# A kernel of eight transformer sub-layers on eight cores: TensorE repeats an identity product at twenty places ahead of its next step

## The chip, the cores and the metric

One Trainium2 chip, the kernel on all 8 of its cores. The metric is the device time in microseconds of the slowest core; the time before is the median of three runs. Each core has a TensorE (PE; matmuls into PSUM, its weight loads shown apart as PEld), a VectorE (DVE), a ScalarE (ACT), a GpSimd (POOL) and a SyncE (SP) that issues the transfers. They run their own instruction lists and wait for one another on semaphores.

## The reference

The input x is (2, 512, 128), a context is (2, 77, 128). Eight sub-layers are added to x one after the other, each on a layer norm of x:

```
x = x + _L0_xattn_ref(_layernorm(x, axis=-1), ctx_1024, ctx_1024, mask_Bx1x1xS2_ik0, L0_xattn_fc_w, L0_xattn_fc_b)
x = x + _L0_ffn_ref(_layernorm(x, axis=-1), L0_ffn_W1, L0_ffn_b1, L0_ffn_W2, L0_ffn_b2)
x = x + _L1_xattn_ref(...)
x = x + _L1_ffn_ref(...)
x = x + _L2_xattn_ref(...)
x = x + _L2_ffn_ref(...)
x = x + _L3_xattn_ref(...)
x = x + _L3_ffn_ref(...)
```

L0 is an attention over the context and a feed-forward with ternary weights; L1 an attention over the context with 16 heads of 64 and a feed-forward with weights and activations rounded to four bits in blocks of 16; L2 an attention over the context and then a whole transformer of four layers, each with causal self-attention (16 heads, 4 key groups) and eight experts of which each token uses two; L3 an attention over the context without projections and a mixture of eight experts. That four-layer transformer takes most of the time.

## The kernel before

A core works on a batch element with its 512 tokens as four tiles of 128, in two halves (h = 0, 1) of two tiles; in the last transformer layer each core keeps only its own 128 tokens (`OWN_HALF`). All cores run the same instruction list.

The order of the work is written out by hand. `transformer_steps()` gives each step a name, a key and a slot in time; sorted by slot they are the list `STEPS`, and every engine walks it and issues its own part of each step. The names that matter here: `ln_features(s, h)` transposes the layer-normed tokens of sub-layer s; `turn2(t, r)` transposes the softmax of the 16-head attention; `input3(h)` and `turn3(t)` transpose the rounded activations of the four-bit feed-forward; `context_rows(4, t)` and `maxima(4, h)` compute the row maxima of the third context attention. In the transformer a sweep i is one key group and one query tile of a layer, listed in `SWEEPS`: `rows(i, pair)` computes scores for the row maxima, which DVE reduces (`negmax`, line 2182), `block` computes score blocks again with the keys on the partitions, `values` multiplies the exponentials with the values (line 1369), and `turn(i)` transposes the sweep's normalised output (line 1377), for which it waits for DVE (`attn_out`, line 2193). A layer's first-half and second-half sweeps lie around the experts (`up`, `gate`, `down`; lines 1427 and 1034 to 1036). `features(l, w, h)` transposes the normed tokens and `project(l, g, h, j)` computes keys, queries and values. Sweeps 10, 26 and 42 hold the same place in layers 0, 1 and 2. Behind `STEPS` stand the last layer's experts on the core's own tokens, then the steps of L3 (`own_features`, the turn of `probs3`, experts of L3).

PSUM has eight banks. Banks 4 and 7 are "spare": the steps in `SPARE_USERS` (`ln_features`, `maxima`, `context_turn`, `stage_out`, `query2`, `values2`, `features`, `project`, `wo`, `route` and some more) take them in turn, and `take_spare` waits, by `wait_read`, until the reader of the user two turns back is done:

```
                n = TURN[part, key] - 2
                if n >= 0:
                    reader, by = reader_of(*users[n])
                    pe.wait_ge(read_signal[reader], number(reader, *by))
```

`ident_bf` is a 128x128 identity in bf16. Two lines of the kernel before multiply with it as the weights and 512 columns moving, in the last layer: line 1320 (with `own_rows`) and line 1342 (with `own_blocks`), to add a mask to scores.

Of the kernel before, what the change touches and what calls it, by code (L numbers as in the profile page):

```python
# [16 lines left out]
P = 128  # L17
# [395 lines left out]
for part, key in STEPS:  # L413
    group = GROUP.get(part, part)
    counts[group] = NUMBER[part, key] = counts.get(group, 0) + 1
BY_NUMBER = {(part, n): key for (part, key), n in NUMBER.items()}

READER = {"ln_features": "x_low", "maxima": "maxima_out", "context_turn": "context_features", "stage_out": "add",
          "ternary_up": "relu", "query2": "query2_out", "values2": "values2_out", "input3": "input3_out",
          "turn3": "turn3_out", "keys_values4": "keys_values4_out", "query4": "query4_low", "mean": "mean_scale",  # L420
# [4 lines left out]
IN_WIDE = ("context_scores", "spread", "keys2", "values_of2", "turn2", "gate3", "up3", "weights3")  # L425

SPARE_USERS = [(part, key) for part, key in STEPS if part in READER and part not in IN_WIDE]
WIDE_USERS = [(part, key) for part, key in STEPS if part in IN_WIDE]
TURN = {step: n for users in (SPARE_USERS, WIDE_USERS) for n, step in enumerate(users)}

# [5 lines left out]
def reader_of(part, key):  # L436
    return ("values_out", key[0:3]) if part == "project" and key[3] == VALUES else (READER[part], key)


def number(part, *key):  # L440
    return NUMBER[part, key]
# [12 lines left out]
def spare_bank(part, *key):  # L454
    return (4, 7)[TURN[part, key] % 2]


def wide_bank(part, *key):
    return (3, 5)[TURN[part, key] % 2]
# [31 lines left out]
def transformer_program(nc, a, out):  # L491
    with ExitStack() as ctx:
        def sb(name, shape, dt=F32):
            return ctx.enter_context(nc.sbuf_tensor(name, shape, dt))
# [6 lines left out]
        bank = [psum[:, i, :] for i in range(8)]  # L501
# [15 lines left out]
        ident_bf = sb("ident_bf", [P, P], BF16)  # L517
# [497 lines left out]
        def _(pe):  # L1015
            def wait_read(users, part, key):

                n = TURN[part, key] - 2
                if n >= 0:
                    reader, by = reader_of(*users[n])  # L1020
                    pe.wait_ge(read_signal[reader], number(reader, *by))

            def take_spare(part, key, n):

                wait_read(SPARE_USERS, part, key)
                return bank[spare_bank(part, *key)][:, 0:n]

            def take_wide(part, key):
                wait_read(WIDE_USERS, part, key)
                return bank[wide_bank(part, *key)]  # L1030
# [7 lines left out]
            def ln_features(s, h):  # L1038

                to = take_spare("ln_features", (s, h), HS)  # L1040
                pe.wait_ge(xn_ready, number("ln_norm", s, h))
                for i, t in enumerate(half_tiles(h)):
                    mm = pe.transpose(to[:, tok(i)], xn[:, t, :], ident[:, :])
                mm.then_inc(features_full, 1)
# [35 lines left out]
            def maxima(s, h):  # L1080

                to = take_spare("maxima", (s, h), HS)
                pe.wait_ge(ctx_max, number("context_max", s, half_tiles(h)[-1]))
                for i in range(TPH):
                    mm = pe.transpose(to[0:BIAS_ROWS, tok(i)], negmax_at[:, i, :], ident[:, :])
                mm.then_inc(maxima_full, 1)
# [28 lines left out]
            def context_turn(s, h):  # L1115
                to = take_spare("context_turn", (s, h), HS)
                pe.wait_ge(ctx_normed, number("context_normal", s, h))
                for t in range(TPH):
                    mm = pe.transpose(to[:, tok(t)], ctx_out[:, h, t, :], ident[:, :])
                mm.then_inc(ctx_turned, 1)  # L1120
# [337 lines left out]
                down(base + NE - 1)  # L1458

            pe.wait_ge(consts_pool, 1)  # L1460
            for part, key in STEPS:
                if part == "ln_features":
                    ln_features(*key)
                elif part == "spread":
# [13 lines left out]
                elif part == "mean":  # L1478

                    to = take_spare("mean", (), 2)  # L1480
# [3 lines left out]
                elif part == "turn_max3":  # L1484
                    to = take_spare("turn_max3", (), P)
                    pe.wait_ge(weights_dve, number("absolute_max3"))
                    pe.transpose(to[0:3, :], wmax[:, :], ident[:, :]).then_inc(max3_full, 1)
                elif part == "spread_max3":
                    to = take_spare("spread_max3", (), 3)
# [53 lines left out]
            own_experts(0, 2, lambda e: stream[:, e, :], loaded2)  # L1543

            def own_features(k):
                pe.wait_ge(own_xn, k)
                pe.transpose(bank[7][:, 0:P], xn[:, OWN, :], ident[:, :]).then_inc(own_tp, 1)


            own_features(1)  # L1550
            pe.wait_ge(own_xT, 1)
            pe.matmul(bank[0][:, 0:SC], xnT[:, own_cols], ctxT[:, :], start=True, stop=True).then_inc(products3, 1)
            pe.wait_ge(shifts3, NORMED3)
            pe.transpose(bank[3][0:SC, 0:P], probs3[:, :], ident[:, :]).then_inc(products3, 1)
            pe.wait_ge(probs_exp3, COPIED3)
            pe.matmul(bank[5][:, 0:P], probs3T[:, :], ctxR[:, :], start=True, stop=True).then_inc(products3, 1)
            own_features(2)
            pe.wait_ge(own_xT, 2)
            pe.matmul(bank[7][:, 0:NE], xnT[:, own_cols], router3[:, :], start=True, stop=True).then_inc(products3, 1)
# [954 lines left out]
```

## Time and profile before

| | |
|---|---|
| median of 3 runs | 833.7 us (833.39 to 834.9) |
| the profiled execution's own time | 834.16 us |
| span of its slowest core (5) | 832.4 us |
| spans of the eight cores | 824.5 to 832.4 us |
| mean granted TensorE clock, by core | 0.881 to 0.890 |
| TensorE busy | 687.4 us, 83% |
| VectorE, ScalarE, GpSimd busy | 63%, 42%, 33% |

The profile shows one execution on its slowest core. A row of instructions gives start, length, engine, line, operation, output and inputs, shapes and count, and in brackets how long its engine had been idle before it and what ended that. "PEclk" is the clock that TensorE was granted, as a share of full speed; for a stretch it is a mean of times at 1.2 and at 2.4 GHz. The lengths of matmuls overlap, since they are pipelined.

### The profile page before, as it was taken

How to read it: one execution, taken by the hardware profiler on the slowest of the kernel's cores; microseconds unless marked ns; L12 is line 12 of the kernel's file. 1: busy time of each engine (PE TensorE's matmuls, PEld its weight loads, DVE VectorE, ACT ScalarE, POOL GpSimd, SP SyncE). 2: the span in 40 equal slices, each digit the busy share in tenths (PEclk: the TensorE clock that was granted, in tenths of full speed). 3: DMA queues.
4: the chain of work that ended last, by engine and by line, in shares of the span. 5: the costliest groups of instructions: out<-in, count | busy, mean ns of one | idle time of the engine just before them, and what ended most of it. 6: DMA issues, size and time to landing. Idle time of an engine off the chain costs nothing.

```text
span 832.4 us, 13608 instructions; the slowest of 8 cores (824.5 to 832.4 us)
## 1 busy us (share of the span) xinstructions
PE 687.4 (83%) x4675; PEld 615.8 (74%) x4675; DVE 526.4 (63%) x1445; ACT 351.3 (42%) x743; POOL 273.3 (33%) x388
## 2 busy tenths in 40 slices
PE   4978597266769789899999889999979989589858
PEld 2867475145758778798999779899978879367747
DVE  4453856773686596766578885675987645662453
ACT  2312354121445465555455564444555523353221
POOL 6222632111464055455202653450145320441000
PEclk9967599557789899799999897999999999689869
DMA  7200000002050000000041000001300003500004
GB/s 213 66 1 1 0 2 0 1 0 83 1 174 4 1 23 13 12 1 2 27 133 32 23 12 1 1 26 58 97 22 12 13 26 96 208 1 1 2 0 156
DMA packets 13277, 32.15 MB, mean 39 GB/s; under 512 B 2917, under 2 KB 6143, under 8 KB 13082
## 3 DMA queue, kind: packets, MB, share of 16 engines
q1 hardware_dynamic: 13210, 31.28, 11.9%
q8 instruction: 39, 0.64, 0.3%
q14 instruction: 28, 0.23, 0.1%
HBM read 31.21 MB, written 0.07 MB: 38 GB/s over the span
## 4 chain that ended last, share of the span: by engine, by line
PE 60%; DVE 18%; issue 9%; POOL 6%; ACT 5%; DMA 1%; SPq 0%; POOLq 0%; DVEq 0%; ACTq 0%
PE psum L1369 10%; PE psum L1034 4%; PE psum L1427 4%; PE psum L1035 3%; PE psum L1036 3%; PE psum L1387 3%; PE psum L1312 3%; PE psum L1347 3%; PE psum L1340 3%; DVE q_parts L2170 2%; DVE negmax L2182 2%; PE psum L1453 2%; PE psum L1111 2%; POOL rot_cos L985 2%; POOL rot_sin L984 2%
## 5 line engine op out<-in xcount | busy, mean ns | idle before, releaser
L1369 PEld LDWEIGHTS psum<-v_ones,probs_block 128*128 128x128 f32 x1088 | 148.8, 201 | 11.7 <-issue 0.8
L1369 PE MATMUL psum<-v_ones,probs_block 128*128 128x65 f32 x1088 | 143.0, 278 | 0.0
L1691 ACT ACTIVATE probs_block<-psum 128x512 f32<-128x512 f32 x136 | 81.1, 599 | 108.1 <-PE psum L1347 106.7
L2182 DVE TENSOR_REDUCE negmax<-psum 128x2 f32<-128x1024 f32 (+3 forms) x104 | 88.0, 849 | 33.4 <-PE psum L1322 12.6
L997 POOL TENSOR_TENSOR q_shift<-ident,negmax 64x256 fp32r<-64x256 f32 x104 | 67.7, 651 | 112.7 <-issue 57.1
L984 POOL TENSOR_TENSOR rot_sin<-rot_sin,rope 128x256 f32<-128x256 f32 x80 | 61.1, 764 | 98.0 <-DVE rot_sin L2155 96.9
L1312 PE MATMUL psum<-k_high,q_parts 128*128 128x512 f32 (+3 forms) x208 | 59.4, 369 | 12.5 <-DVE negmax L2182 7.8
L2170 DVE TENSOR_TENSOR q_parts<-rot_cos,q_parts 64x256 fp32r<-64x256 f32 (+1 forms) x112 | 60.0, 536 | 13.2 <-ACT q_parts L1683 11.2
L985 POOL TENSOR_TENSOR rot_cos<-rot_cos,rot_sin 128x256 f32<-128x256 f32 (+1 forms) x88 | 64.4, 732 | 6.9
L1340 PE MATMUL psum<-q_parts,k_high 128*128 128x512 f32 x136 | 63.8, 469 | 2.9 <-DVE y L2227 2.9
L1347 PE MATMUL psum<-q_shift,k_low 128*128 128x512 f32 x136 | 59.9, 440 | 4.7 <-POOL q_shift L997 4.7
L1682 ACT CAST q_shift<-rot_cos 64x256 fp32r<-64x256 f32 (+1 forms) x112 | 43.7, 390 | 39.8 <-POOL rot_cos L985 38.4
L1034 PE MATMUL psum<-x_high,w_high 128*128 128x256 f32 x192 | 58.5, 305 | 0.6 <-issue 0.6
L977 POOL TENSOR_TENSOR rstd<-var_eps,half_power 128x2 f32<-128x2 f32 (+1 forms) x16 | 11.1, 691 | 142.9 <-DVE var_eps L2060 142.9
L1035 PE MATMUL psum<-x_high,w_low 128*128 128x256 f32 x192 | 54.9, 286 | 0.0
L1036 PE MATMUL psum<-x_low,w_high 128*128 128x256 f32 x192 | 54.7, 285 | 0.0
L1427 PE MATMUL psum<-stream,hmo 128*128 128x128 f32 x384 | 51.8, 278 | 1.6 <-DVE hmo L2218 1.6
L2154 DVE TENSOR_TENSOR rot_cos<-psum,rope 128x256 f32<-128x256 f32 x80 | 33.5, 419 | 26.3 <-PE psum L1036 25.6
L1793 ACT ACTIVATE sil<-psum 128x512 f32<-128x512 f32 x48 | 28.7, 598 | 47.5 <-PE psum L1036 45.3
L1427 PEld LDWEIGHTS psum<-stream,hmo 128*128 128x128 f32 x384 | 46.7, 191 | 2.7 <-DVE hmo L2218 2.6
L1312 PEld LDWEIGHTS psum<-k_high,q_parts 128*128 128x128 f32 x208 | 34.0, 204 | 17.3 <-issue 9.9
L2218 DVE TENSOR_TENSOR hmo<-psum,sil 128x512 f32<-128x512 f32 x48 | 32.9, 686 | 20.6 <-ACT sil L1793 18.1
(367 smaller groups left out, 1632.2 us busy)
## 6 DMA issues: line engine op xcount, KB each, us to landing
stream<-in_expert_w SPq DMA_DIRECT2D x32, 384.0 KB, 3.2
stream<-in_expert_w SPq DMA_DIRECT2D x8, 768.0 KB, 5.9
aw<-in_attn_w SPq DMA_DIRECT2D x16, 224.0 KB, 2.5
wo_sb<-in_wo SPq DMA_DIRECT2D x4, 512.0 KB, 3.6
rope<-in_rope SPq DMA_DIRECT2D x1, 1024.0 KB, 5.3
nv_space<-in_nvw SPq DMA_DIRECT2D x1, 768.0 KB, 11.2
work<-in_l1wq SPq DMA_DIRECT2D x1, 512.0 KB
work<-in_l1wk SPq DMA_DIRECT2D x1, 512.0 KB
```

Source lines behind the costliest of these rows:

```text
L984: link(pool.tensor_tensor(to_s, to_s, angle, ALU.mult))
L985: pool.tensor_tensor(to_c, to_c, to_s, ALU.add).then_inc(rope_done, 1)
L1034: pe.matmul(to, w[0], x_high[:, cols], start=True, stop=False)
L1035: pe.matmul(to, w[1], x_high[:, cols], start=False, stop=False)
L1036: return pe.matmul(to, w[0], x_low[:, cols], start=False, stop=True)
L1312: pe.matmul(to, q_parts[:, g, 2 * pair + e, query_cols_in_half(l, qt)], k_high[:, g, 0:n], start=e == 0 or not pair_in_bank(i), stop=False)
L1340: pe.matmul(to, k_high[:, g, tok(kb)], q, start=True, stop=False)
L1347: pe.matmul(to, k_low[:, g, tok(kb)], q_shift[:, g, :, query_cols_in_half(l, qt)], start=False, stop=True).then_inc(block_full, 1)
L1369: mm = pe.matmul(bank[5 + i % 2][:, h * VC:(h + 1) * VC], probs_block[:, b % PBUFS, tok(h)], v_ones[:, g, kb, :], start=first and h == 0, ...
L1427: mm = pe.matmul(bank[output_bank(l, h, e, n)][:, tok(t)], hmo[:, n % 2, c * HS + t * P:c * HS + (t + 1) * P], stream[:, e, 2 * FF2 + c * ...
L1691: nc.scalar.activation(probs_block[:, b % PBUFS, :], bank[2 + b % SBUFS], ACT.Exp).then_inc(block_exp, 1)
L2182: nc.vector.tensor_reduce(negmax[:, i % 3, 2 * pair:2 * pair + 2], scores, AX.X, ALU.max, negate=True).then_inc(max_done, 1)
```

## The change

`FILL` names twenty places: eighteen steps of `STEPS` and two behind them, with a number for each. Before the step TensorE waits for the reader of the spare bank that the next spare user will take (which may be this step or a later one), and then repeats, so many times, a matmul of the identity with itself, four copies side by side (512 columns, bf16), into that bank. Nobody reads the result; the next user overwrites it. At the two places behind `STEPS` the bank is 4, without a wait. The numbers add up to 183 matmuls. Everything else is unchanged, on all engines.

```
+FILL = {
+    ("rows", 41, 1): 4, ("turn2", 0, 0): 25, ("turn", 24): 5, ("own_features", 1): 13, ("features", 2, 0, 0): 6,
+    ("ln_features", 2, 0): 14, ("rows", 8, 1): 6, ("input3", 1): 7, ("context_rows", 4, 1): 8, ("rows", 0, 0): 5,
+    ("features", 3, 0, 1): 11, ("project", 0, 0, 0, 0): 3, ("project", 3, 1, 2, 1): 3, ("rows", 25, 1): 7,
+    ("features", 3, 1, 2): 4, ("turn3", 1): 32, ("maxima", 4, 0): 4, ("turn", 26): 16, ("turn", 10): 3,
+    ("turn_probs3",): 7,
+}
...
+SPARE_TURNS = set(SPARE_USERS)
...
+            def keep_busy(n, to):
+
+                for _ in range(n):
+                    pe.matmul(to, ident_bf[:, :], ident_bf[:, :].unsqueeze(1).broadcast_to([P, 4, P]), start=True, stop=True)
+
+            def fill(part, key, taken):
+
+                n = FILL.get((part,) + key, 0)
+                if n and taken < len(SPARE_USERS):
+                    wait_read(SPARE_USERS, *SPARE_USERS[taken])
+                    keep_busy(n, bank[spare_bank(SPARE_USERS[taken][0], *SPARE_USERS[taken][1])])
+                return taken + ((part, key) in SPARE_TURNS)
...
             pe.wait_ge(consts_pool, 1)
+            taken = 0
             for part, key in STEPS:
+                taken = fill(part, key, taken)
...
             def own_features(k):
+                keep_busy(FILL.get(("own_features", k), 0), bank[4])
                 pe.wait_ge(own_xn, k)
...
+            keep_busy(FILL.get(("turn_probs3",), 0), bank[4])
             pe.wait_ge(shifts3, NORMED3)
```

TensorE's instructions around `turn(26)` in the kernel before: score block (lines 1344, 1347), values (1369), the transposes of the sweep's output (1377), the next score block:

```order
L1347 MATMUL psum<-q_shift,k_low 128x512 [waits shift_ready]
L1369 MATMUL psum<-v_ones,probs_block 128x65 [waits outT_ready,values_ready,block_exp]
L1369 MATMUL psum<-v_ones,probs_block 128x65 x3
L1377 MATMUL psum<-ident,attn_out 128x128 [waits out_normed]
L1377 MATMUL psum<-ident,attn_out 128x128
L1340 MATMUL psum<-q_parts,k_high 128x512 [waits block_exp]
```

The same place on TensorE now; line numbers are 22 higher in the changed file, the fill is on line 1035:

```order
L1369 MATMUL psum<-q_shift,k_low 128x512 [waits shift_ready]
L1391 MATMUL psum<-v_ones,probs_block 128x65 [waits outT_ready,values_ready,block_exp]
L1391 MATMUL psum<-v_ones,probs_block 128x65 x3
L1035 MATMUL psum<-ident_bf 128x512 [waits rotated]
L1035 MATMUL psum<-ident_bf 128x512 x15
L1399 MATMUL psum<-ident,attn_out 128x128 [waits out_normed]
L1399 MATMUL psum<-ident,attn_out 128x128
L1362 MATMUL psum<-q_parts,k_high 128x512 [waits block_exp]
```

Sixteen matmuls stand between the values and the transposes, and ahead of them a wait on `rotated` (a projection whose output DVE has read). No instruction has changed its order.

TensorE at `turn2(0, 0)` before: the scores of the second tile (line 1196), then the transposes of the first tile's softmax (1205) and those of the other half's normed tokens (1043):

```order
L1196 MATMUL psum<-keyB,work 128x154 [waits ctx_max,scores2_shifted,prepared_out,q2_out]
L1196 MATMUL psum<-keyB,work 128x154 x7
L1205 MATMUL psum<-ident,probs_space 77x128 [waits probs2_normed,prepared_out]
L1205 MATMUL psum<-ident,probs_space 77x128 x3
L1205 MATMUL psum<-ident,probs_space 77x128 [waits probs2_normed,prepared_out]
```

And now:

```order
L1218 MATMUL psum<-keyB,work 128x154 [waits ctx_max,scores2_shifted,prepared_out,q2_out]
L1218 MATMUL psum<-keyB,work 128x154 x7
L1035 MATMUL psum<-ident_bf 128x512 [waits q2_out]
L1035 MATMUL psum<-ident_bf 128x512 x24
L1227 MATMUL psum<-ident,probs_space 77x128 [waits probs2_normed,prepared_out]
L1227 MATMUL psum<-ident,probs_space 77x128 x3
L1227 MATMUL psum<-ident,probs_space 77x128 [waits probs2_normed,prepared_out]
```

Here 25 matmuls have come in between, behind a wait on `q2_out` that an earlier step already has.

## Rows read from the trace of the kernel before

**Rows 1.** The page: span, busy time of TensorE, its granted clock in 40 slices.
```profile
span 832.4 us, 13608 instructions; the slowest of 8 cores (824.5 to 832.4 us)
...
PE 687.4 (83%) x4675; PEld 615.8 (74%) x4675; DVE 526.4 (63%) x1445; ACT 351.3 (42%) x743; POOL 273.3 (33%) x388
...
PEclk9967599557789899799999897999999999689869
```

**Rows 2.** Spans and mean granted clock of two of the cores.
```profile
core 1: 827.4 us, clock 0.888
...
core 5: 832.4 us, clock 0.881
```

**Rows 3.** The chain that ended last, core 5, line 1320: start, us, what.
```profile
725.78 0.89 PE psum L1320 x2
...
737.10 0.45 PE psum L1320 x2
```

**Rows 4.** Stretches, core 5, turn(10), (26), (42) to (12), (28), (44): length, engines' busy, clock.
```profile
343.80:363.20 19.40, 19.27 (x105) 17.85 (x105) 12.76 (x27) 10.37 (x24) 8.14 (x11) 0.75 0.01 1
496.60:517.80 21.20, 21.05 (x105) 19.50 (x105) 12.76 (x27) 10.38 (x25) 8.14 (x12) 0.68 0.00 1
649.00:664.10 15.10, 14.04 (x100) 12.98 (x101) 9.11 (x17) 7.56 (x17) 4.84 (x8) 1.00 0.01 4
```

The columns of busy time are PE, PEld, DVE, ACT and POOL, in us with the count of instructions; then come the clock, and the DMA share and rate.

**Rows 5.** The same view, core 1, turn(26) to turn(28).
```profile
494.30:512.90 18.60, 17.93 (x106) 16.68 (x106) 13.11 (x28) 10.57 (x24) 7.88 (x12) 0.82 0.01 1
```

**Rows 6.** The timeline, core 5, at the places of the change, in order of time.
```profile
71.28 0.66 PE L1043 MATMUL psum<-ident,xn 128*128 128x128 f32 x2 [1.93 <-DVE xn L1831]
...
92.89 1.96 PE L1205 MATMUL psum<-ident,probs_space 128*77 128x128 f32 x8 [3.65 <-POOL probs_space L971]
97.14 0.66 PE L1043 MATMUL psum<-ident,xn 128*128 128x128 f32 x2 [2.29 <-DVE xn L1831]
...
152.82 0.58 PE L1246 MATMUL psum<-ident_bf,hq_bf 128*128 128x128 bf16 x4 [5.92 <-DVE hq_bf L1970]
...
160.36 0.48 DVE L1901 SCALAR_TENSOR_TENSOR x<-psum,alpha,x 128x256 f32<-128x256 f32 x1
160.59 0.37 PE L1229 MATMUL psum<-ident_bf,xq_bf 128*128 128x128 bf16 x2 [5.40 <-DVE xq_bf L1970]
...
174.77 0.72 PE L1076 MATMUL psum<-kB_high,x_high 128*128 128x462 f32 x1 [1.80 <-DVE negmax_at L1883]
...
178.93 0.65 PE L1085 MATMUL psum<-ident,negmax_at 128*112 128x128 f32 x2 [1.69 <-DVE negmax_at L1883]
...
305.92 0.70 PE L1312 MATMUL psum<-k_high,q_parts 128*128 128x512 f32 x2 [0.51 <-DVE negmax L2182]
...
343.82 0.69 PE L1377 MATMUL psum<-ident,attn_out 128*128 128x128 f32 x2 [2.33 <-DVE attn_out L2193]
...
464.47 0.66 PE L1312 MATMUL psum<-k_high,q_parts 128*128 128x384 f32 x1 [0.89 <-DVE negmax L2182]
...
496.63 0.44 PE L1377 MATMUL psum<-ident,attn_out 128*128 128x128 f32 x2 [2.33 <-DVE attn_out L2193]
...
712.51 0.66 PE L1270 MATMUL psum<-ident,xn 128*128 128x128 f32 x2 [3.16 <-DVE xn L2066]
...
776.01 0.30 PE L1270 MATMUL psum<-ident,xn 128*128 128x128 f32 x1 [2.28 <-DVE xn L2066]
...
793.72 0.33 PE L1547 MATMUL psum<-ident,xn 128*128 128x128 f32 x1 [3.26 <-DVE xn L2386]
...
797.43 0.50 PE L1554 MATMUL psum<-ident,probs 128*77 128x128 f32 x1 [2.32 <-DVE probs L2404]
```

They are, in this order: ln_features(2,0), turn2(0,0), the next ln_features, turn3(1), DVE's add of that half, input3(1), context_rows(4,1), maxima(4,0), rows(8,1), turn(10), rows(25,1), turn(26), features(3,0,1), features(3,1,2), own_features(1) and the turn of probs3.

**Rows 7.** Stretches behind four of the places, core 5, columns as in rows 4.
```profile
71.30:78.00 6.70, 6.47 (x30) 6.00 (x30) 2.23 (x5) 3.76 (x10) 3.17 (x4) 0.56 0.01 2
97.20:105.10 7.90, 6.96 (x34) 6.56 (x35) 4.31 (x5) 4.82 (x12) 4.93 (x3) 0.54 0.00 1
180.10:187.00 6.90, 6.88 (x35) 6.81 (x36) 6.38 (x18) 4.22 (x7) 0.00 (x0) 0.55 0.00 0
776.90:780.20 3.30, 3.30 (x16) 3.30 (x17) 2.56 (x16) 2.02 (x4) 0.00 (x0) 0.50 0.00 0
```

## The prediction

> **What bounds the kernel now.** I read the page first: TensorE is busy 83% of the 832.4 us span, and the row of its granted clock has dips all along it [rows 1]. Which core ends last comes next: core 5 at 832.4 us and clock 0.881, core 1 at 827.4 us and 0.888 [rows 2]. The profiled execution took 834.2 us, 1.8 us more than its longest span and 0.5 us more than the median of 833.7.
>
> The clock has two levels here, 1.2 and 2.4 GHz, so a mean of 0.88 says that TensorE spent 24% of the span at 1.2. What that costs is read in two ways. For one operation: the chain of waits has the pair of 128x512 bf16 matmuls with `ident_bf` on line 1320, the same form as the filling matmul, at 0.89 us in a stretch at 1.2 GHz and 0.45 us in one at 2.4 GHz [rows 3]. So one filling matmul costs 0.445 us or 0.225 us. For a whole stretch: from turn(26) to turn(28) of the second layer, core 5 took 21.2 us at a mean clock of 0.68 and core 1 took 18.6 us at 0.82, with the same matmuls but for one [rows 4, 5]. Time at 1.2 GHz is length times 2 x (1 - clock): 13.6 and 6.7 us. The difference of 6.9 us made 2.6 us of time: **0.38 us for each microsecond at 1.2 GHz**, in attention, where DVE and ACT hide a part. The third layer ran the same steps in 15.1 us at full clock [rows 4]; its other engines had less to do, so I use it as a lower end only.
>
> **The change, place by place.** It adds 183 matmuls of 128x512 and removes nothing. A fill stands ahead of a wait, in program order, so whatever part of it is longer than the idle time there makes TensorE late; and where it keeps the clock up, the work behind it is shorter. Each place is idle time against fill [rows 6], then what the clock gives back. The fill's own wait, for the reader of the bank, I take as over: it asks for the reader two users back, and the step itself soon asks the same.
>
> turn(26), 16 matmuls: 3.6 us in an idle time of 2.33, 1.3 late. The 13.6 us at 1.2 GHz behind it [rows 4] are worth 5.2. Net -3.9. On core 1, with 6.7 us, only 2.5 - 1.3 = 1.2 is won.
> turn(10), 3 matmuls: 0.7 us in 2.33, no delay. The stretch behind it has clock 0.75 over 19.4 us [rows 4], so 9.7 us at 1.2 GHz: -3.7. The end bounds are 0 (1.6 us of idle time remain, and the clock drops all the same) and -4.3 (19.4 against 15.1).
> ln_features(2,0), 14 matmuls: 3.15 us in 1.93, 1.2 late. Behind it TensorE is busy 6.47 of 6.7 us at clock 0.56 [rows 7]: 5.9 us at 1.2 GHz, at most 2.95 saved; a part is conversions on ACT and DVE, I take 2.4. Net -1.2.
> turn2(0,0), 25 matmuls: 5.6 us at 2.4 GHz and 11.1 us at 1.2, in an idle time of 3.65, with 2.29 more before the next transposes of xn [rows 6]. At full clock the surplus of 2 us is hidden by that second idle time, whose end is set by DVE; at half clock 5.2 us would be left. Behind it 7.9 us at clock 0.54, TensorE busy 6.96 [rows 7]: 7.3 us at 1.2 GHz, at most 3.6. I take 2.5 with no delay: -2.5, ends -3.6 and +5.2.
> turn3(1), 32 matmuls: 7.2 us in 5.92, 1.3 late; input3(1), 7 matmuls: 1.6 us in 5.40. The delay of the first costs nothing: DVE computes alone from 152.8 on, it adds the product of line 1153 only at 160.36, and TensorE is idle 5.40 us after it [rows 6]. If the fill ran all at half clock it would take 14.2 us, 8.3 late, and about 3 of these would come through. Zero.
> context_rows(4,1), 8 matmuls at 1.2 GHz: 3.6 us in 1.80, 1.8 late. maxima(4,0), 4 matmuls: at most 1.8 in 1.69 [rows 6]. If the clock has risen by then, the six matmuls of the mask between them save about 1.2, and the stretch 180.1 to 187.0, busy 6.88 of 6.9 us at clock 0.55 [rows 7], is 6.2 us at 1.2 GHz: at most 3.1, I take 2.9. Net -2.3; ends -2.5 and +1.9.
> Fills in the middle of attention where the clock is mostly up anyway: rows(8,1), 1.35 us in 0.51, +0.8; rows(25,1), 1.6 us in 0.89, +0.7 [rows 6]. features(2,0,0), turn(24), rows(41,1), rows(0,0) and project(3,1,2,1) are 23 matmuls more, 5.2 us; bounds 0 and 5.2, of which I take 1.8, since each has some idle time of its own. project(0,0,0,0) with 3 is in the same class. Together +3.3. They may also keep the clock up in executions that come to them at another moment; nothing is counted for it.
> The last layer and the tail: features(3,0,1), 2.5 us in 3.16; features(3,1,2), 0.9 in 2.28; own_features(1), 2.9 in 3.26; turn_probs3, 1.6 in 2.32 [rows 6]. No delay at full clock. What follows each is short work between waits on DVE; a 1.2 GHz stretch of 3.3 us full of matmuls follows features(3,1,2), clock 0.50 [rows 7], half of it 1.65. I take 0.8 there (one idle of 1.4 us is left) and 1.1 for the other three: -1.9, ends 0 and -3.
>
> Sum: -3.9 - 3.7 - 1.2 - 2.5 - 2.3 + 3.3 - 1.9 = -12.2 us. 834.2 - 12.2 = 822.0, or 0.5 less for the median: **821.5 us**. Core 1 wins 2.7 less, but begins 5.0 lower, so core 5 or one like it still ends last.
>
> A rule weighed against this: turn(10) and turn(26) each had 2.33 us of idle time ahead and a stretch partly at 1.2 GHz behind [rows 4, 6]. The Trainium skill, "TensorE: Matmul & The Clock Gate", Part 1, What's actually happening, says that the throttled state is the default and activity releases it; the trace agrees. The same page, Part 4, PE-mode transpose, says that a transpose is not counted as TensorE being busy in the same way. An identity product is close to a transpose; by that rule the fills would release nothing, and the sum would be that of the slower rival.
>
> **The rivals.**
> (1) Forecast, net -8 to -17 (817 to 826): 0.60.
> (2) Absorbed: TensorE gets ahead and DVE, ACT or POOL set the pace. Then only the attention part counts, -3.9 - 3.7 + 3.3, and -2 from the rest: 827.5. For it: DVE is 63% busy and the 0.38 already shows that more than a fifth of the cold time is hidden. Against: TensorE is 97% busy or more in two of the three stretches of [rows 7] that carry the early terms. 0.19.
> (3) Larger: all of the upper ends (-5.2 + 0 for turn(26), -4.3, -1.8, -3.6, -2.5, -3, and +1.5 for the small ones), -19: 814. For it: the cores differ by up to 8 us only in when the clock drops, and more activity makes fewer drops on the last core. 0.11.
> (4) Moved: every us of shift brings other short waits under the drop of the clock, and as much comes back as was won. This needs some 32 us more at 1.2 GHz (12.2 / 0.38) elsewhere. 833.5, on either side: 0.06.
> (5) Slower, by one mechanism: the identity product doesn't hold the clock up. All gains vanish and the long fills run largely at 1.2 GHz: turn2 +5.2, turn3 +3, ln_features +3.4 (4 at 2.4 GHz, 10 at 1.2: 5.3 against 1.93), context_rows and maxima +1.9, turn(26) +2.3 and the rest +6: +21.8, 855.5. It decides as soon as the clock still drops behind turn(26) and turn(10). Against it: line 1320 and 1342 are the same product with the identity as weights, and the clock is full from 736 on with them in it. 0.04.
>
> **How the numbers follow.** A change under 0.2% (1.7 us) can't be told from none here. Cases 1 to 3 are faster: 0.90; case 4 is split in 0.03 same and 0.03 slower, with case 5: 0.07 slower. The range goes from 812, below case 3, to 830, above case 2; it leaves out cases 4 and 5 and the far side of 3.
>
> **What would show it.** The mean clock of the slowest core rises from 0.881 to 0.92 or more, and TensorE's matmuls are 183 more. turn(26) to turn(28) takes about 16 us at a clock near 1.0 on every core, turn(10) to turn(12) about 15.5. The product of line 1153 is late by 1.3 us, and the DVE add at 160.36 is not later against its neighbours. The idle time before rows(8,1) is gone and the step starts 0.8 later after its predecessor. If the fills show 0.43 us each where I have 0.22, or the clock falls within turn(26) to turn(28), the prediction fails at its largest term; if the clock is up and the stretches are no shorter, case 2 is right.

## The result, and the profile after

The changed kernel takes **820.9 us** (median of four runs, 820.3 to 822.9) against 833.6 us for the kernel before on the same chip (four runs, 832.8 to 834.9). The ratio is 0.985, 95% interval 0.983 to 0.987: 12.6 us less. Some executions of a kernel, whichever it is, run several per cent longer, with the cores of one die at a lower clock: the ratios and intervals below leave them out, the medians in us don't, and the two can differ by about 1 us. The profiled execution took 820.75 us, its slowest core 818.9 us.

The page of the changed kernel, with its span, TensorE's busy time, the granted clock in 40 slices and the group of the filling matmuls:

```profile
span 818.9 us, 13974 instructions; the slowest of 8 cores (814.2 to 818.9 us)
PE 705.1 (86%) x4858; PEld 611.6 (75%) x4858; DVE 526.7 (64%) x1445; ACT 349.2 (43%) x743; POOL 272.4 (33%) x388
PEclk9977898977889899999999999999999998899999
L1035 PE MATMUL psum<-ident_bf 128*128 128x512 bf16 x183 | 48.9, 418 | 0.1
```

Against [rows 1], TensorE is busy 17.7 us longer in a span that is 13.5 us shorter: the 183 fills hold it for 48.9 us, and the other matmuls take 31.2 us less than before. That is only possible because they ran faster, and the row of the clock shows where. The 418 ns in the fills' row is the length of one from start to end, and these lengths overlap; 48.9 us for 183 are 0.27 us each, between the prediction's 0.225 and 0.445. So by my estimate some 35 of them ran at 1.2 GHz. The cores, in the view of spans and clocks:

```profile
core 1: 818.7 us, clock 0.929
core 2: 814.2 us, clock 0.943
core 3: 818.9 us, clock 0.931
```

Against [rows 2]: 0.881 to 0.931 on the slowest core. Time at 1.2 GHz is span times 2 x (1 - clock): 198 us on core 5 before, 113 us on core 3 now. The cores also lie closer together, 4.7 us from first to last against 7.9, and the metric is that of the last.

Three stretches of core 3, which answer to [rows 4]: turn(10) to turn(12), turn(26) to turn(28), turn(42) to turn(44) (us, busy time by engine, granted clock):

```profile
core 3: us, PE busy (x) PEld busy (x) DVE busy (x) ACT busy (x) POOL busy (x), PEclk, DMA share, GB/s
338.40:355.10 16.70, 14.88 (x105) 13.68 (x105) 13.08 (x28) 10.38 (x24) 7.92 (x11) 1.00 0.00 1
490.80:506.50 15.70, 14.71 (x106) 13.60 (x104) 12.16 (x27) 10.49 (x24) 6.99 (x10) 1.00 0.01 2
637.50:652.60 15.10, 14.03 (x100) 12.96 (x100) 9.12 (x17) 7.52 (x17) 4.86 (x8) 1.00 0.02 7
...
711.30:762.60 51.30, 45.17 (x266) 35.16 (x265) 25.47 (x65) 21.38 (x53) 14.87 (x27) 0.91 0.01 2
```

The first was 19.4 us at 0.75 and is 16.7 at 1.00; the second was 21.2 at 0.68 and is 15.7 at 1.00. Both are so, to within 0.1 us, on all eight cores. Before, only three cores had 21.2 us in the second; the other five had 18.1 to 18.5, and they win less. The third had full clock already and hasn't changed: 15.1 us. The last row is a place the prediction didn't price, project(3,1,2,1) to features(3,1,2), and it comes back below.

The fills and the steps behind them on core 3 answer to [rows 6] (start, length, then idle time before and what ended it):

```profile
68.86 4.60 PE L1035 MATMUL psum<-ident_bf 128*128 128x512 bf16 x14
...
73.30 0.27 PE L1065 MATMUL psum<-ident,xn 128*128 128x128 f32 x1
...
90.69 6.30 PE L1035 MATMUL psum<-ident_bf 128*128 128x512 bf16 x25
...
96.83 0.27 PE L1227 MATMUL psum<-ident,probs_space 128*77 128x128 f32 x1
...
146.06 7.07 PE L1035 MATMUL psum<-ident_bf 128*128 128x512 bf16 x32
...
160.74 0.48 DVE L1927 SCALAR_TENSOR_TENSOR x<-psum,alpha,x 128x256 f32<-128x256 f32 x1
...
160.97 0.27 PE L1251 MATMUL psum<-ident_bf,xq_bf 128*128 128x128 bf16 x1 [4.51 <-DVE xq_bf L1996]
...
299.60 1.46 PE L1035 MATMUL psum<-ident_bf 128*128 128x512 bf16 x6
...
300.71 0.58 PE L1334 MATMUL psum<-k_high,q_parts 128*128 128x512 f32 x1
...
335.90 0.81 PE L1035 MATMUL psum<-ident_bf 128*128 128x512 bf16 x3
...
338.39 0.33 PE L1399 MATMUL psum<-ident,attn_out 128*128 128x128 f32 x1 [1.68 <-DVE attn_out L2219]
...
455.90 2.43 PE L1035 MATMUL psum<-ident_bf 128*128 128x512 bf16 x7
457.98 0.52 PE L1334 MATMUL psum<-k_high,q_parts 128*128 128x384 f32 x1
...
487.32 3.62 PE L1035 MATMUL psum<-ident_bf 128*128 128x512 bf16 x16
...
490.77 0.38 PE L1399 MATMUL psum<-ident,attn_out 128*128 128x128 f32 x2
```

A step behind a fill that still shows idle time, as at 338.39 (1.68 us left), was not made late. One without any can be late: turn(26) at 490.77 starts 3.45 us after its fill began, where the idle time had been 2.33, so it is 1.1 us late. Two rows are worth a second look. In the first, 14 matmuls take 4.60 us where 3.15 were expected, so about half of them ran at 1.2 GHz (on four of the eight cores none did). And the seven matmuls at rows(25,1), at 455.90, take 2.43 us for 1.7 at full clock. It is the same on cores 1 and 7, which with core 3 are the three that end last.

Place by place, from the start of each step on core 5 before and core 3 now:

| stretch | core 5 before | core 3 after | change | terms of the prediction in it |
|---|---|---|---|---|
| start to rows(0,0) | 227.50 | 222.85 | -4.65 | -6.0 (ln_features, turn2, turn3, context_rows and maxima) |
| rows(0,0) to turn(10) | 116.32 | 115.54 | -0.8 (median of the cores: +0.3) | +0.8 (rows(8,1)) |
| turn(10) to turn(26) | 152.81 | 152.38 | -0.4 | -3.0 (turn(10) -3.7, rows(25,1) +0.7) |
| turn(26) to features(3,0,1) | 215.88 | 211.27 | -4.6 | -3.9 (turn(26)) |
| features(3,0,1) to the end | 119.89 | 116.86 | -3.0 | -1.9 |
| sum | 832.4 | 818.9 | -13.5 | -14.0, and +1.8 for the other small fills: -12.2 |

### The profile page after: what moved, and what is told of

Read it like the earlier page. It is cut to its first block, busy times and chain, and to the rows that moved or that the text cites. A ratio compares the mean times of both kernels' runs of the same rounds, so it can differ in the third digit from the quotient of the medians.

```text
span 818.9 us, 13974 instructions; the slowest of 8 cores (814.2 to 818.9 us)
## 1 busy us (share of the span) xinstructions
PE 705.1 (86%) x4858; PEld 611.6 (75%) x4858; DVE 526.7 (64%) x1445; ACT 349.2 (43%) x743; POOL 272.4 (33%) x388
## 3 DMA queue, kind: packets, MB, share of 16 engines
q1 hardware_dynamic: 13210, 31.28, 12.4%
## 4 chain that ended last, share of the span: by engine, by line
PE 60%; DVE 16%; issue 10%; ACT 7%; POOL 6%; DMA 1%; SPq 0%; POOLq 0%; DVEq 0%; ACTq 0%
PE psum L1391 9%; PE psum L1449 4%; PE psum L1056 4%; PE psum L1058 3%; PE psum L1057 3%; PE psum L1409 3%; PE psum L1334 3%; PE psum L1369 2%; PE psum L1362 2%; DVE q_parts L2196 2%; PE psum L1133 2%; PE psum L1035 2%; DVE negmax L2208 2%; POOL rot_cos L994 2%; POOL rot_sin L993 2%
## 5 line engine op out<-in xcount | busy, mean ns | idle before, releaser
L1391 PEld LDWEIGHTS psum<-v_ones,probs_block 128*128 128x128 f32 x1088 | 142.2, 193 | 10.8 <-issue 0.8
L1391 PE MATMUL psum<-v_ones,probs_block 128*128 128x65 f32 x1088 | 137.0, 270 | 0.0
L2208 DVE TENSOR_REDUCE negmax<-psum 128x2 f32<-128x1024 f32 (+3 forms) x104 | 88.0, 848 | 31.9 <-PE psum L1344 12.2
L1362 PE MATMUL psum<-q_parts,k_high 128*128 128x512 f32 x136 | 61.9, 455 | 2.6 <-DVE y L2253 2.6
L1369 PE MATMUL psum<-q_shift,k_low 128*128 128x512 f32 x136 | 58.2, 428 | 4.8 <-POOL q_shift L1006 4.8
L1035 PE MATMUL psum<-ident_bf 128*128 128x512 bf16 x183 | 48.9, 418 | 0.1
L2244 DVE TENSOR_TENSOR hmo<-psum,sil 128x512 f32<-128x512 f32 x48 | 32.9, 686 | 21.2 <-ACT sil L1819 19.0
```

What stands on the lines that cost most here:

```text
L1362: pe.matmul(to, k_high[:, g, tok(kb)], q, start=True, stop=False)
L1391: mm = pe.matmul(bank[5 + i % 2][:, h * VC:(h + 1) * VC], probs_block[:, b % PBUFS, tok(h)], v_ones[:, g, kb, :], start=first and h == 0, ...
L2208: nc.vector.tensor_reduce(negmax[:, i % 3, 2 * pair:2 * pair + 2], scores, AX.X, ALU.max, negate=True).then_inc(max_done, 1)
```

## The experiments

All kernels differ from the changed one in the entries of `FILL` alone, but for two, which have its entries and another filling instruction. Entries are shown in part and not in the order of the file. Where a stretch is given for all cores, a core's time runs from the first matmul of one step to the first of the other, in the one profiled execution of each kernel. Each ratio is to the kernel before, run beside it (833.4 to 834.6 us).

**The two turns alone.** Only the two places whose waits and clock the prediction rests on most.

```
+FILL = {
+    ('turn', 26): 16,
+    ('turn', 10): 3,
+}
```

> Only two of the twenty places keep their fill: turn(10) with 3 matmuls and turn(26) with 16; the other 164 filling matmuls are gone. Theory of the forecast (each place gives back its own stretch at 1.2 GHz, at 0.38 us for each microsecond): turn(10) to turn(12) takes 16.8 us as in the changed kernel, turn(26) to turn(28) 15.8, and the slowest core is 5 to 8 us shorter than before, 826 to 829. Rival, position: what the fills win at one place is lost or won by where later short waits fall, so that the two stretches are shorter but the whole is within 2 us of before. Rival, joint: the early fills are needed for these stretches to be at full clock, and turn(10) to turn(12) stays at 19.4.

Measured: 828.4 us, ratio 0.9936 (0.9915 to 0.9957), 5.3 us less, within the 826 to 829 expected.

**Everything else.** The dictionary of the changed kernel without these two entries, 164 matmuls.

> The complement: all places but turn(10) and turn(26), 164 filling matmuls. Forecast: what is left of the sum, -4.6, plus what the wait before transposes of sweeps costs again: 829, with turn(10) to turn(12) at 19.4 us and turn(26) to turn(28) at 18.6 to 21.2 again. If gains add up, the time won here and the time won with the two places alone make the 12.6 us of the changed kernel to within 2 us. Rival, position: the two do not add up, they miss by more than 2 us.

Measured: 824.2 us, ratio 0.9883 (0.9850 to 0.9915), 9.5 less by the medians and 9.8 by the ratio, more than the 829 us expected. The stretches behind the two turns, on core 5 of the first and then of the second kernel:

```profile
493.30:509.10 15.80, 14.76 (x106) 13.62 (x104) 12.28 (x27) 10.50 (x24) 7.05 (x11) 1.00 0.01 2
```

```profile
337.20:354.00 16.80, 14.93 (x106) 13.72 (x106) 13.18 (x28) 10.40 (x24) 7.93 (x12) 1.00 0.01 1
488.60:508.20 19.60, 19.47 (x105) 18.18 (x105) 12.68 (x27) 10.34 (x24) 8.13 (x11) 0.74 0.00 1
```

Behind turn(26) the drop is there without the fill (clock 0.74, on seven of eight cores) and gone with it on all eight: its own 16 matmuls do that. Over all kernels measured the count is as clear. With this fill (16 matmuls of 512 columns, in one kernel 32, in one as transposes), turn(26) to turn(28) is at full clock on 64 of 64 cores (eight kernels), without it on 2 of 40 (five kernels).

Behind turn(10) the three matmuls are enough: it is at full clock on all eight cores with the two turns alone, and on 64 of 64 over those eight kernels (one has six). But they aren't always needed. Without a fill there the stretch is at full clock on six of eight cores here, on seven of eight with the early fills alone and on seven of eight with the small fills alone (both below), on none before and on none with the late fills alone. The kernel with the early fills has no fill for 150 us ahead. When a core gets to turn(10) doesn't settle it: before, the cores got there between 339.8 and 343.8 us, all with the drop, and with the small fills alone five cores got there between 341.7 and 343.0 us, all without it.

The two gains add up to 15.1 us by the ratios, where the change has 12.4. That surplus is within what the intervals allow; that the gains overlap is seen in the stretch behind turn(10), which both kernels have at full clock, on eight and on six cores.

**Transposes for fills.** Each matmul of 512 columns becomes four transposes of 128.

```
-                    pe.matmul(to, ident_bf[:, :], ident_bf[:, :].unsqueeze(1).broadcast_to([P, 4, P]), start=True, stop=True)
+                    for c in range(4):
+                        pe.transpose(to.bitcast(BF16)[:, tok(c)], ident_bf[:, :], ident_bf[:, :])
```

> All twenty places as in the change, but each filling matmul of 512 columns is replaced by four transposes of the identity of 128 columns each, the same number of columns. Theory that columns moved through TensorE hold the clock up, whatever they compute: mean clock 0.93 or more, time within 3 us of the changed kernel's 821 (a transpose of 128 columns in bf16 takes 56 ns at 2.4 GHz in this kernel, four 0.224 us). Rival, the Trainium skill's rule that a transpose is not counted as TensorE being busy in the same way (TensorE: Matmul & The Clock Gate, Part 4: PE-mode transpose): the clock stays near 0.88 and the fills only cost, 840 to 856.

Measured: 821.9 us, ratio 0.9848 (0.9815 to 0.9882). Its cores:

```profile
core 0: 816.3 us, clock 0.944
...
core 6: 817.5 us, clock 0.929
```

The clock is that of the changed kernel, and so is the time, as expected. From turn(26) to turn(28), where everything but this fill had left seven of eight cores with a drop, all eight are at full clock and take 15.7 us. The slower rival's rule, which the prediction took from the Trainium skill, "TensorE: Matmul & The Clock Gate", Part 4, PE-mode transpose, does not hold for these transposes: they kept the clock up as matmuls did. The profile lists them as MATMUL, so it is the kernel's `pe.transpose` and not the profile that says what they are.

**Without the eight small fills** (rows(0,0), rows(8,1), rows(25,1), rows(41,1), turn(24), features(2,0,0), project(0,0,0,0), project(3,1,2,1)), which the prediction costed at +3.3, and **these eight alone**.

```
-    ("rows", 41, 1): 4, ("turn", 24): 5, ("features", 2, 0, 0): 6, ("rows", 8, 1): 6,
-    ("rows", 0, 0): 5, ("project", 0, 0, 0, 0): 3, ("project", 3, 1, 2, 1): 3, ("rows", 25, 1): 7,
```

> The eight small fills in the transformer and ahead of it are taken out: rows(0,0), rows(8,1), rows(25,1), rows(41,1), features(2,0,0), turn(24), project(0,0,0,0), project(3,1,2,1), 39 matmuls. Forecast: they only cost, 3.3 us, so 817.5 to 819. Rival, protection: they keep the clock from dropping right behind them (a drop costs 1.3 us for each 3.4 us at 1.2 GHz), so without them the time is the same or up to 4 us longer, and stretches at 1.2 GHz appear around sweeps 8, 25 and 41.

> Only the eight small fills, 39 matmuls: rows(0,0) 5, rows(8,1) 6, rows(25,1) 7, rows(41,1) 4, features(2,0,0) 6, turn(24) 5, project(0,0,0,0) 3, project(3,1,2,1) 3. The prediction's term is that they cost 3.3 us and give nothing: 836.5 to 837. The run without them was 0.8 us faster than the changed kernel at most, so the size is in doubt. Rival, protection: they keep the clock up behind them on the cores that lose it there (sweeps 25 to 26, and 8 to 10): 832 to 834, with fewer microseconds at 1.2 GHz than before.

Measured without them: 820.1 us, ratio 0.9829 (0.9801 to 0.9857), which can't be told from the change itself. Measured alone: 831.6 us, ratio 0.9949 (0.9929 to 0.9969), so 4.3 us faster and not 3.3 slower. The rival of the second expectation, protection, gave 832 to 834. One place shows it best. From project(3,1,2,1) to features(3,1,2), core 5 of the kernel before, then core 5 with the eight alone:

```profile
721.85:776.01 54.16, 46.22 (x261) 35.83 (x261) 25.91 (x65) 22.34 (x56) 15.81 (x28) 0.84 0.00 1
```

```profile
716.60:766.65 50.05, 42.12 (x262) 33.13 (x260) 25.42 (x65) 21.42 (x53) 14.88 (x27) 0.96 0.01 4
```

Three matmuls ahead of it, and 17.3 us at 1.2 GHz become 4.0, worth 4.1 us here, and 3.9 to 5.7 on all eight cores (54.3 us before, 48.6 to 50.4 now). How much of the 4.3 us this place makes isn't shown. The core that ended last, core 7, won it too, but kept the drop at turn(10) and took 61.0 us from features(3,1,2) to the end, where the cores of the kernel before took 56.0 to 59.7.

That the small fills aren't missed in the full set has a reason in the same stretch: without them it takes 51.5 us on most cores, with a fill on features(3,0,1) 9 us earlier. But that fill alone doesn't do it. With the late fills alone four of eight cores still take 54 us, and with the early fills alone, and nothing within 500 us, five of eight take 51.8. And at rows(25,1) the fill costs: in the changed kernel the 5.7 us that end with that step become 7.4 on cores 1, 3 and 7, which is where these cores lose what the others lose at turn(14) (below).

**The early six alone, and the late four alone.**

```
+FILL = {("turn2", 0, 0): 25, ("ln_features", 2, 0): 14, ("input3", 1): 7, ("context_rows", 4, 1): 8, ("turn3", 1): 32, ("maxima", 4, 0): 4}
...
+FILL = {("own_features", 1): 13, ("features", 3, 0, 1): 11, ("features", 3, 1, 2): 4, ("turn_probs3",): 7}
```

> Only the six fills of the first stages: ln_features(2,0), turn2(0,0), turn3(1), input3(1), context_rows(4,1), maxima(4,0). By the terms of the prediction, -1.2 -2.5 +0 -2.3: 827.5. By the stretches of the changed kernel's trace up to rows(0,0), which are 4.3 us shorter than before: 829. If the two places of the sweeps need these fills (joint theory), turn(10) to turn(12) is at full clock here too without its own fill, as in six cores of the run without the two: then 826 or less.

> Only the four fills of the last layer and the tail: features(3,0,1), features(3,1,2), own_features(1), turn_probs3. The prediction gave them -1.9: 831.5. The trace of the changed kernel has the steps from features(3,0,1) to the end 3.4 us shorter than before: 830. Rival, position: that stretch was shorter only because the core came to it at another moment; then 833 to 834.

Measured: 827.0 us for the early, ratio 0.9919 (0.9889 to 0.9949); 832.9 for the late, 0.9996 (0.9987 to 1.0005). The late ones shorten features(3,0,1) to the end from 119.8 to 115.8 us on four of the six cores whose records are complete, but two still take 119.0 and 119.3, and the metric is the slowest core's. A gain that misses some cores of eight can be no gain at all. By the terms of the prediction the first was expected at 827.5 and the second at 831.5.

**Without the three long early fills** (ln_features, turn2, turn3: 71 matmuls, 16 us of TensorE).

```
-    ("turn2", 0, 0): 25,
-    ("ln_features", 2, 0): 14,
-    ("turn3", 1): 32,
```

> The change without its three longest early fills, ln_features(2,0) 14, turn2(0,0) 25 and turn3(1) 32. By the prediction's terms (-1.2, -2.5, 0) the time is 824.6. By the stretches of the changed kernel's trace (from the start to input3(1) 159.9 us against 159.8 before, the delays of the fills and what the clock gave back are equal) 820 to 821.5. Rival, protection of what follows: context_rows and maxima no longer come with the clock up, 823 or more.

Measured: 823.8 us, ratio 0.9864 (0.9844 to 0.9884), against 0.9851 with them: 1.1 us, and by the two intervals anything from -1.3 to 3.5; the prediction's terms for the three make 3.7. Start to rows(0,0) takes 222.9 us without and 222.0 with them, in the median of the six cores whose records are complete. What follows doesn't need them: from maxima(4,0) to project(0,0,0,0) all eight cores take 30.8 us with and without. The chain of waits of the changed kernel tells why (start, length, what):

```profile
69.06 4.40 PE psum L1035 x14
...
95.43 1.35 DVE rowsum L1967
96.97 1.69 DVE xn L1857 x2
```

The fill at ln_features is on the chain with 4.40 us, while at turn2 the chain runs through DVE's softmax and norm: TensorE is not what is late there, so its clock is worth little.

**The two turns with twice the fill**, 6 and 32 matmuls.

```
+FILL = {
+    ('turn', 10): 6,
+    ('turn', 26): 32,
+}
```

> Only turn(10) and turn(26) have fills, twice as many matmuls: 6 and 32. Against the run with 3 and 16 (828.4): the 3 more at turn(10) stay inside the idle time and cost nothing; the 16 more at turn(26) come through whole, 16 x 0.225 = 3.6 us: 832. Rival, slack behind the place takes them up: 828 to 829.

Measured: 832.3 us, ratio 0.9973 (0.9955 to 0.9992), slower than with 3 and 16 by 3.9 us in the medians and 3.1 us by the ratios; 832 was expected. On core 5:

```profile
339.94 1.46 PE L1032 MATMUL psum<-ident_bf 128*128 128x512 bf16 x6
342.43 0.44 PE L1396 MATMUL psum<-ident,attn_out 128*128 128x128 f32 x2 [1.04 <-DVE attn_out L2216]
```

```profile
490.10 7.07 PE L1032 MATMUL psum<-ident_bf 128*128 128x512 bf16 x32
...
497.00 0.27 PE L1396 MATMUL psum<-ident,attn_out 128*128 128x128 f32 x1
```

Three matmuls more at turn(10) only eat idle time (1.04 us left); sixteen more at turn(26) are late in full, 16 x 0.22 = 3.5 us, and buy nothing: turn(26) to turn(28) takes 15.7 us as before them. A fill costs its length less the idle time.

**A quarter of the columns**: 183 matmuls of 128 columns.

```
+                    pe.matmul(to[:, 0:P], ident_bf[:, :], ident_bf[:, :], start=True, stop=True)
```

> All twenty places with the same number of matmuls, each of 128 columns in place of 512, so each fill is a quarter as long. Theory that what counts is how much of the wait TensorE is at work: little of the clock comes back, mean 0.89 to 0.91, 829 to 832, and turn(10) to turn(12) is near 19.4 us again. Rival, that instructions count and not columns: clock 0.93 and, with almost no delay from the fills, 815 to 818.

Measured: 830.1 us, ratio 0.9953 (0.9940 to 0.9966). The clock rises less, and the time falls less, both as expected; turn(26) to turn(28) is at full clock on five of the eight cores, and so is turn(10) to turn(12), which was expected near 19.4 us and is so on three. Two of its cores:

```profile
core 4: 819.3 us, clock 0.910
core 5: 828.6 us, clock 0.896
```

**More places.** The small fills out, ln_features cut to 8 and turn2 to 16, and fourteen waits more filled, among them

```
+    ('context_turn', 0, 1): 18,
+    ('project', 0, 3, 0, 0): 16,
+    ('turn', 14): 4,
+    ('turn', 30): 4,
...
```

> A version meant to be faster: the eight small fills are out, ln_features(2,0) has 8 and turn2(0,0) 16, and fourteen other waits of 1.5 to 5 us that stand ahead of stretches at 1.2 GHz get a fill about as long as they are, 146 matmuls: context_turn(0,1) 18, scores2(1) 12, turn3(0) 15, context_rows(4,0) 16, (4,2) 11 and (4,3) 6, maxima(4,1) 5, project(0,3,0,0) 16, features(0,1,0) 11, turn(14) and turn(30) 4 each, features(2,1,1) 10, project(3,0,1,0) 10, own_features(2) 8. Without the small ones the time was 820. Some 130 us at 1.2 GHz are left there; if two thirds go, at the 0.1 us per microsecond that the change won on average (12.6 us for 83 us), 811 to 814. At 0.38 us each it would be near 790. Rival, other engines: these waits are where DVE sets the pace, the clock goes to 0.97 and the time stays at 818 to 820.

Measured: 822.5 us, ratio 0.9869 (0.9853 to 0.9884), with the highest clock of all kernels, 0.946 to 0.954, and yet no faster than the change. Both the 811 to 814 expected and the rival's 818 to 820 were missed (and 12.6 us over 83 is 0.15 for each, not 0.1 as the expectation has it). Two of its fills on core 0:

```profile
52.30 5.71 PE L1056 MATMUL psum<-ident_bf 128*128 128x512 bf16 x18 [5.03 <-DVE nvb_weights L2050]
...
238.13 6.22 PE L1056 MATMUL psum<-ident_bf 128*128 128x512 bf16 x16 [4.23 <-DVE rot_sin L2202]
```

These fills stand *behind* the wait they should have covered: the reader of the bank they write is late itself, so TensorE first idles for 5.03 and 4.23 us and then computes fills for 5.71 and 6.22 us. The first costs nothing by ln_features(2,0), which begins at 70.2 us in the median of the cores, for 70.1 before. The second does: rows(0,0) to turn(10) takes 121.1 us, for 116.4 without it. The prediction took a fill's own wait as over, which held at its twenty places but isn't a rule.

**The chosen places.** Nine of those fourteen, without the two above and three more, context_rows(4,0) with 10 for 16; ln_features and turn2 stay at 8 and 16:

```
+    ('scores2', 1): 12,
+    ('context_rows', 4, 0): 10,
+    ('context_rows', 4, 2): 11,
+    ('context_rows', 4, 3): 6,
+    ('maxima', 4, 1): 5,
+    ('features', 0, 1, 0): 11,
+    ('turn', 14): 4,
+    ('turn', 30): 4,
+    ('features', 2, 1, 1): 10,
```

> A version meant to be the fastest: the eight small fills out, ln_features(2,0) 8 and turn2(0,0) 16, and of the added places only those whose fill began at once and whose stretch got shorter in the run with more places: scores2(1) 12, context_rows(4,0) 10, (4,2) 11, (4,3) 6, maxima(4,1) 5, features(0,1,0) 11, turn(14) 4, turn(30) 4, features(2,1,1) 10. Left out are the two whose fill stood behind its own late wait (context_turn(0,1), project(0,3,0,0)) and those that cost as much as they gave. From the stretches of that run against the one without small fills: -0.7 at turn2, -1.6 before project(0,0,0,0), -1.6 each behind turn(14) and turn(30), -1.0 behind rows(41,1): 813.5. Rival, other engines set the pace once the clock is up: 818 to 820.

Measured: **815.3 us**, ratio 0.9759 (0.9740 to 0.9778): faster than the change by another 0.9%, and nearer to the 813.5 expected than to the rival's 818. The largest part is early: start to rows(0,0) takes 216.9 us in the median of the cores, for 221.2 in the changed kernel. One of its places shows what had become of the gain at turn(10). From turn(14) to turn(15), core 5 of the changed kernel, then core 5 of this one:

```profile
369.60:377.70 8.10, 8.10 (x50) 7.63 (x51) 4.25 (x11) 2.17 (x4) 2.54 (x5) 0.79 0.00 0
```

```profile
364.40:370.90 6.50, 6.50 (x50) 6.16 (x51) 4.18 (x11) 2.17 (x4) 2.55 (x5) 1.00 0.01 3
```

On core 5 before, this stretch had full clock and took 6.5 us; with the drop at turn(10) gone, it takes 8.1 on five of the eight cores. A drop had moved 30 us down. Over the twelve kernels without a fill at turn(14), none of the 23 cores with the drop at turn(10) has one at turn(14), and 55 of the 73 without it have. Four matmuls at turn(14) end that, on all eight cores.

## Why the prediction was right in its total, and where its steps were not

The forecast was 821.5 us and the time is 820.9, within its range and by its first case. The mechanism is shown, not only argued, where the prediction put its largest term: the fill at turn(26) keeps the full clock behind it (two turns alone against all the rest), shorter fills do less (a quarter of the columns), and a fill's price is its length less the idle time (twice the fill). Of its signs, the clock of the slowest core (0.931, at least 0.92 foretold), 183 matmuls more, turn(26) to turn(28) in about 16 us (15.7), and the DVE add near 160 hardly later (160.74 against 160.36) came true; turn(10) to turn(12) in about 15.5 us did not (16.7). But the total is that of terms which missed on both sides, and that it came within 0.6 us is in part luck:

- **turn(26)**, -3.9: the stretch lost 5.5 us on the slowest core, and the delay was 1.1; turn(26) to features(3,0,1) is 4.6 us shorter. Right, to under 1 us. On core 1, where 1.2 was foretold, it is 1.4 (212.7 to 211.3).
- **turn(10)**, -3.7, mis-sized: its stretch took 16.7 us, not 15.5. The 0.38 was too high here: 9.7 us at 1.2 GHz gone gave 2.7 us, 0.28 each. The lower end, the third layer's 15.1, couldn't be reached either: it has DVE busy for 9.1 us in it, the first layer's 13.1. And of the 2.7 us most comes back: turn(10) to rows(25,1) is only about 1.0 us shorter on every core, on five cores by a drop at turn(14) and on the other three, the slowest among them, by the slow fill at rows(25,1). The case "moved" was right for this one place.
- **ln_features and turn2**, -3.7 together: between nothing and 2 us. The first fill ran about half at 1.2 GHz on the slowest core (4.60 us instead of 3.15) and made its step 2 us later than before; the second gains clock where DVE is on the chain. This part was the "absorbed" case.
- **context_rows and maxima**, -2.3: about -4. In the median of the cores, input3(1) to maxima(4,0) fell from 18.3 to 17.8 us, where a small delay was expected, and maxima to project(0,0,0,0) from 34.2 to 30.8.
- **The eight small fills**, +3.3: in the full set the ratios give +1.8 us, with an interval from -1.1 to 4.7, which neither confirms nor refutes the size. What failed is "nothing is counted" for keeping the clock up: alone, they are worth -4.3.
- **The last layer and the tail**, -1.9: -3.0, but not where it was priced. The prediction's own places past features(3,1,2) gave next to nothing: 56.4 us to the end before, 56.3 now. The gain is the stretch of 54.2 us behind project(3,1,2,1), with 17.3 us at 1.2 GHz, which the trace of before shows and no term priced (now 51.3).

By the table, the early terms and turn(10) came out 3.9 us worse than priced (1.3 and 2.6). The other stretches came out 3.4 us better, 5.2 with the 1.8 us that were priced for small fills inside these rows and don't show. The table sets one core against another, so a microsecond of any row may be the choice of core, as in its second row. The terms that failed were taken from the clock of single stretches; what else waits there, and where the drop goes next, they left out. The sum of the third case comes to 814.8 and not 814, which changes nothing.

What is open: what decides whether a drop occurs at turn(10) without a fill. Work far ahead of it changes that, and the core's time of arrival alone doesn't explain it.

## What to carry to other kernels

Where TensorE's granted clock falls behind a wait, repeated matmuls ahead of the waiting step can hold it, at 0.22 us for 512 columns less the idle time; measure well past the stretch behind it, since a drop avoided may come back 30 us later. Put a fill only where its own operands and its bank are free when the wait begins, and only ahead of work that TensorE itself makes late. With eight cores, it has to hold on every one of them. A small fill can keep a long stretch at full clock, as the three matmuls at project(3,1,2,1) did on all eight cores, or run at 1.2 GHz itself and cost, as the seven at rows(25,1) did on the three slowest.

## What the runs showed of the hardware that was not expected

- Transposes of an identity held the clock up as well as matmuls: 0.929 to 0.944 on the eight cores, against 0.929 to 0.945.
- A drop at turn(10) vanished on seven of eight cores when only work more than 150 us ahead had been changed, and on those seven it then appeared behind turn(14), 8.1 us for 6.5.
- Three matmuls of 512 columns (0.81 us) in a wait of 2.33 us, with 1.68 us of it left idle, were enough at turn(10): full clock on all eight cores with nothing filled ahead of it.
- Taking 85 us at 1.2 GHz off the slowest core (198 to 113) gave 13.5 us, 0.16 for each; the prediction's 0.38 came from attention. The fills' own delay is in the 0.16, and elsewhere the other engines may hide more; the share of each isn't shown.
- A higher clock is not a shorter time: 0.950 with 819.7 us (more places, core 0), 0.941 with 813.1 us (chosen places, core 5).
